# The drain of a two-layer transformer kernel: from a common software pipeline to one written-out list per engine

**Profiler page.** How to read it: one execution, slowest core, us unless ns; L and a number is a source line. 1 busy time by engine, 2 the same in 40 slices (tenths; PEclk the granted TensorE clock), 3 DMA queues, 4 the chain that set the end, 5 groups by cost and what they waited for, 6 DMA issues and landing times.

```text
span 1275.5 us, 24752 instructions
## 1 busy us (share of the span) xinstructions
PE 1130.9 (89%) x8485; PEld 940.2 (74%) x8485; DVE 866.8 (68%) x2092; ACT 486.8 (38%) x1127; POOL 541.8 (42%) x585
## 2 busy tenths in 40 slices
PE   6999998999988999996568889999998999999977
PEld 5898898888887888885457678887864666666644
DVE  4757778777677787868767545765534578888753
ACT  5542333332432433341223333333313556555521
POOL 1111222243243424334332235565663357777764
PEclk9999999999999999996678989999999999999999
DMA  5402010100101010010545768666651000100010
GB/s 168 153 2 92 1 43 1 51 19 27 47 14 56 19 56 19 30 36 18 178 154 167 215 127 172 106 112 106 112 100 50 10 9 26 34 18 18 18 34 17
DMA packets 73089, 84.02 MB, mean 66 GB/s; under 512 B 11768, under 2 KB 63064, under 8 KB 72968
## 3 DMA queue, kind: packets, MB, share of 16 engines
q1 hardware_dynamic: 56040, 60.67, 16.0%
q0 software_dynamic: 14592, 19.41, 9.0%
q10 hardware_dynamic: 2336, 2.36, 0.6%
HBM read 49.83 MB, written 32.58 MB: 65 GB/s over the span
## 4 chain that ended last, share of the span: by engine, by line
PE 44%; DVE 24%; DMA 11%; issue 8%; POOL 6%; ACT 5%; SPq 2%; DVEq 0%; POOLq 0%; ACTq 0%
PE bank L516 4%; PE bank L1503 4%; PE bank L518 4%; PE bank L517 4%; DMA xs<-xg,slot 3%; PE bank L577 3%; PE bank L2017 3%; DMA x_sh<-y_sb,xe 3%; DMA yt<-y_sb,xe 2%; PE bank L1998 2%; DVE at_lo L926 2%; PE bank L1447 2%; PE bank L2032 2%; PE bank L2049 2%; PE bank L565 2%
## 5 line engine op out<-in xcount | busy, mean ns | idle before, releaser
L743 ACT ACTIVATE qk<-bank,b_col 128x256 f32<-128x256 f32 x256 | 107.1, 471 | 217.9 <-PE bank L518 215.5
L416 POOL TENSOR_TENSOR probs<-shifted,rowinv 64x512 f32<-64x512 f32 x64 | 70.9, 1108 | 274.7 <-DVE rowinv L914 208.2
L516 PE MATMUL bank<-xt_hi,w_hi 128*128 128x256 f32 x512 | 152.5, 298 | 5.3 <-DVE w_lo L878 4.9
L517 PE MATMUL bank<-xt_lo,w_hi 128*128 128x256 f32 x512 | 146.2, 286 | 0.0
L518 PE MATMUL bank<-xt_hi,w_lo 128*128 128x256 f32 x512 | 146.1, 285 | 0.0
L759 ACT ACTIVATE at_hi<-bank,b_col 128x256 fp32r<-128x256 f32 x128 | 53.7, 471 | 135.2 <-PE bank L577 135.2
L516 PEld LDWEIGHTS bank<-xt_hi,w_hi 128*128 128x128 f32 x512 | 100.1, 195 | 6.5 <-issue 4.5
L1559 ACT ACTIVATE act_e<-bank 128x176 f32<-128x176 f32 x112 | 35.5, 317 | 176.5 <-PE bank L1449 176.4
L1891 POOL TENSOR_TENSOR k_bd<-qk_bd,bd_mask 128x512 f32<-128x512 f32 x64 | 67.2, 1055 | 79.0 <-PE bank L2017 67.2
L517 PEld LDWEIGHTS bank<-xt_lo,w_hi 128*128 128x128 f32 x512 | 99.9, 195 | 0.0
L518 PEld LDWEIGHTS bank<-xt_hi,w_lo 128*128 128x128 f32 x512 | 99.4, 194 | 0.0
(11 more groups left out here) (305 smaller groups left out, 3175.6 us busy)
## 6 DMA issues: line engine op xcount, KB each, us to landing
xe<-xs SPq DMA_DIRECT2D x80, 136.0 KB, 2.4
e_stage<-w_up SPq DMA_DIRECT2D x18, 352.0 KB
terms<-w_qkv SPq DMA_DIRECT2D x12, 512.0 KB, 5.1
down<-w_down SPq DMA_DIRECT2D x16, 176.0 KB
xs<-zero SPq DMA_DIRECT2D x17, 136.0 KB, 2.3
yt<-zero ACTq DMA_DIRECT2D x1, 2176.0 KB, 8.3
xin<-x SPq DMA_DIRECT2D x8, 256.0 KB, 3.4
terms<-w_o SPq DMA_DIRECT2D x4, 512.0 KB, 4.3
```

Of the source, the lines that this page charges most:

```text
L416: pool.tensor_tensor(probs[r, :, SEQ * s:SEQ * s + SEQ], expd[r, :, :], rowinv[r, :].unsqueeze(2).broadcast_to([SEQ, TC * GH, SEQ]), ALU.m ...
L516: nc.tensor.matmul(out, l_hi, r_hi, start=start, stop=False, skip_group_check=True)
L517: nc.tensor.matmul(out, l_hi, r_lo, start=False, stop=False, skip_group_check=True)
L743: ins = nc.scalar.activation(qk[:, par, hh, o, :], p_proj[hh % 2][:, o * TOK:o * TOK + TOK], ACT.Identity, bias=b_col[:, o, h:h + 1])
```

**Old kernel.**

- time, median of 3 runs: 1281.09 us (1272.28 to 1282.21)
- the profiled execution's own time: 1277.29 us
- its span: 1275.5 us
- mean granted TensorE clock: 0.963 of full speed
- busy: PE / DVE / ACT / POOL: 89% / 68% / 38% / 42%
- chain that ended last: PE / DVE / DMA / issue / POOL / ACT: 44% / 24% / 11% / 8% / 6% / 5%

**Task.**

```python
x = x + attn(_layernorm(x))     # differential attention, then a filter along the sequence and an RMS norm
...
    attn = irfft(rfft(attn1) - lambda_full * rfft(attn2), filtered)  # the kernel: one product with a fixed matrix ("mix")
    attn = attn * rsqrt(mean(attn * attn, axis=-1) + EPS) * rms_weight   # power -0.5 of the mean square
    return attn @ Wout
x = x + xattn(_layernorm(x), ctx)
...
    y = Z + summary                                   # z_sum: normalised row plus a row per sequence
    return (y - mu) / sqrt(var + LN_EPS) * gamma + beta   # y_stats, norm_y; y_sum adds it to x
x = x + ffn(_layernorm(x))
...
    x_q = ternary_quantize(x, TH_X, SC_X)             # x_stats, x_apply
    return einsum('bsd,od->bso', x_q, w_rram)         # xq_transpose, xq_copy, ffn
```

**Change tried.** The common loop ends with step `NBLK - 1`, and every engine gets a list of what is left, in which `a`, `b`, `c` are blocks 5, 6 and 7. In the lists the mixing product of block 7 comes before the output projection of block 6; VectorE clamps its result before the fourth norm's statistics of block 5; GpSimd takes the power of block 7's mean squares before its work for block 6; the additions `z_sum` of blocks 6 and 7 and `y_sum` of blocks 5, 6 and 7 move from GpSimd to VectorE, with beta added to `x` by itself. `zn`, the normalised rows, has two buffers, so `norm_z` waits for the `y_sum` of two blocks back. The fillers of the drain are set anew.

```diff
-                ("rp", [P, TC, 2 * DIM]), ("rq", [P, 2 * DIM]), ("zn", [P, TC, DIM]), ("hi_q", [P, TC, DIM]), ("xa", [P, TC, DIM]),
+                ("rp", [P, TC, 2 * DIM]), ("rq", [P, 2 * DIM]), ("zn", [P, 2, TC, DIM]), ("hi_q", [P, TC, DIM]), ("xa", [P, TC, DIM]),
...
-    for t in range(-1, NBLK + 3):
+    for t in range(-1, NBLK):
         for n, off in (("at", 2), ("wout", 2), ("circ", 1), ("xqt", 3), ("ffn", 3), ("val", -1)):
             if 0 <= t - off < NBLK:
                 PB[n, t - off] = len(PB)
+    for n, back in (("at", 2), ("circ", 1), ("wout", 2), ("xqt", 3), ("ffn", 3), ("at", 1), ("wout", 1), ("xqt", 2),
+                    ("ffn", 2), ("xqt", 1), ("ffn", 1)):
+        PB[n, NBLK - back] = len(PB)
...
-            pool.tensor_tensor(zn[:, :, :], zn[:, :, :], bc[:, :, :], ALU.add).then_inc(S["z_sum"], 1)
+            z = zn[:, b % 2, :, :]
+            pool.tensor_tensor(z, z, bc[:, :, :], ALU.add).then_inc(S["z_sum"], 1)
 
         def y_sum(b):
             pool.wait_ge(S["y_norm"], b + 1)
-            chain(pool.tensor_tensor(zn[:, :, :], zn[:, :, :],
-                                     gamma_r[:, :].unsqueeze(1).broadcast_to([P, TC, DIM]), ALU.mult))
-            chain(pool.tensor_tensor(zn[:, :, :], zn[:, :, :],
-                                     beta_r[:, :].unsqueeze(1).broadcast_to([P, TC, DIM]), ALU.add))
-            pool.tensor_tensor(x4[:, b % 2, :, :], x4[:, b % 2, :, :], zn[:, :, :], ALU.add
+            z = zn[:, b % 2, :, :]
+            chain(pool.tensor_tensor(z, z, gamma_r[:, :].unsqueeze(1).broadcast_to([P, TC, DIM]), ALU.mult))
+            chain(pool.tensor_tensor(z, z, beta_r[:, :].unsqueeze(1).broadcast_to([P, TC, DIM]), ALU.add))
+            pool.tensor_tensor(x4[:, b % 2, :, :], x4[:, b % 2, :, :], z, ALU.add
...
+        a, b, c = NBLK - 3, NBLK - 2, NBLK - 1
+        power(3, a)
+        power(4, a)
+        rms(c, 0)
+        rms(c, 1)
+        power(2, b)
+        power(3, b)
+        power(2, c)
+        power(4, b)
+        power(3, c)
+        power(4, c)
...
-        DRAIN = {("mix", NBLK): 6, ("xqt", NBLK): 8, ("ffn", NBLK): 5, ("at", NBLK + 1): 20,
-                 ("wout", NBLK + 1): 3, ("xqt", NBLK + 1): 20, ("ffn", NBLK + 1): 2,
-                 ("xqt", NBLK + 2): 50, ("ffn", NBLK + 2): 2}
-        for t in range(-1, NBLK + 3):
+        for t in range(-1, NBLK):
...
-                    keep_busy(p_s[0], DRAIN.get(("at", t), 0))
...
+        g, a, b, c = NBLK * NUNIT - 1, NBLK - 3, NBLK - 2, NBLK - 1
+        turn_exp(g)
+        for n in range(3):
+            pv(g - 2 + n)
+        keep_busy(p_s[0], 2)
+        attn_t(b)
+        keep_busy(p_s[0], 5)
+        mix(c)
+        keep_busy(p_s[0], 6)
+        wout(b)
+        keep_busy(p_s[0], 16)
+        xq_transpose(a)
+        keep_busy(p_s[0], 2)
+        ffn(a)
+        keep_busy(p_s[0], 4)
+        attn_t(c)
+        keep_busy(p_s[0], 3)
+        wout(c)
+        keep_busy(p_s[0], 28)
+        xq_transpose(b)
+        keep_busy(p_s[0], 2)
+        ffn(b)
+        keep_busy(p_s[0], 16)
+        xq_transpose(c)
+        keep_busy(p_s[0], 2)
+        ffn(c)
...
-            wait(act, S["y_sum"], b)
-            apply(2, b, x4[:, b % 2], zn, "z_norm")
+            wait(act, S["y_sum"], b - 1)
+            apply(2, b, x4[:, b % 2], zn[:, b % 2], "z_norm")
 
         def norm_y(b):
-            apply(3, b, zn, zn, "y_norm")
+            apply(3, b, zn[:, b % 2], zn[:, b % 2], "y_norm")
...
+        g, a, b, c = NBLK * NUNIT - 1, NBLK - 3, NBLK - 2, NBLK - 1
+        copy_exp(g - 1)
+        copy_exp(g)
+        at_copy(b)
+        norm_y(a)
+        rms(c)
+        square(c)
+        norm_z(b)
+        at_copy(c)
+        norm_y(b)
+        norm_z(c)
+        norm_y(c)
...
+        def z_sum(b):
+            dve.wait_ge(S["z_norm"], b + 1)
+            dve.wait_ge(S["d_bc"], 32 * (b + 1))
+            z = zn[:, b % 2, :, :]
+            nc.vector.tensor_tensor(z, z, bc[:, :, :], ALU.add).then_inc(S["z_sum"], 1)
+
+        def beta_sum(b):
+            x = x4[:, b % 2, :, :]
+            ch(nc.vector.tensor_tensor(x, x, beta_r[:, :].unsqueeze(1).broadcast_to([P, TC, DIM]), ALU.add))
+
+        def y_sum(b):
+            dve.wait_ge(S["y_norm"], b + 1)
+            x, z = x4[:, b % 2, :, :], zn[:, b % 2, :, :]
+            ch(nc.vector.tensor_tensor(z, z, gamma_r[:, :].unsqueeze(1).broadcast_to([P, TC, DIM]), ALU.mult))
+            nc.vector.tensor_tensor(x, x, z, ALU.add).then_inc(S["y_sum"], 1)
...
+        a, b, c = NBLK - 3, NBLK - 2, NBLK - 1
+        beta_sum(a)
+        rms_end(b)
+        scale(c, 1, 0)
+        scale(c, 1, 1)
+        y_sum(a)
+        cut(c)
+        x_stats(a)
+        rms(c)
+        wout(b)
+        z_stats(b)
+        x_apply(a)
+        xq_copy(a)
+        ffn(a)
+        rms_end(c)
+        z_sum(b)
+        y_stats(b)
+        beta_sum(b)
+        wout(c)
+        z_stats(c)
+        y_sum(b)
+        x_stats(b)
+        z_sum(c)
+        y_stats(c)
+        beta_sum(c)
+        x_apply(b)
+        y_sum(c)
+        x_stats(c)
+        xq_copy(b)
+        ffn(b)
+        x_apply(c)
+        xq_copy(c)
+        ffn(c)
```

More of the change, by code:

```diff
@@ L2129, in tensor @@
                 if u == 3 and blocks(t - 2):
-                    keep_busy(p_s[0], DRAIN.get(("wout", t), 0))
                     wout(t - 2)
@@ L2134, in tensor @@
                 if u == 4 and blocks(t - 1):
-                    keep_busy(p_s[0], DRAIN.get(("mix", t), 0))
                     mix(t - 1)
                 if u == 5 and blocks(t - 3):
-                    keep_busy(p_s[0], DRAIN.get(("xqt", t), 0))
                     xq_transpose(t - 3)
                 if u == 6 and blocks(t - 3):
-                    keep_busy(p_s[0], DRAIN.get(("ffn", t), 0))
                     ffn(t - 3)
@@ L2404, in z_stats @@
             norm_stats(2, b, x4[:, b % 2])
+        def z_sum(b):
[11 more added lines that the diff above has]
+            nc.vector.tensor_tensor(x, x, z, ALU.add).then_inc(S["y_sum"], 1)
         def y_stats(b):
             dve.wait_ge(S["z_sum"], b + 1)
-            norm_stats(3, b, zn)
+            norm_stats(3, b, zn[:, b % 2])
         def x_stats(b):
```

**Estimate beforehand.** The drain is bound by the last three blocks' serial chains between engines, not throughput. Savings of 7.1 and 3.3 us sum to 10.4, less about 1 for hand-offs; from 1281.1 (profiled 1277.3) it forecast 1270.5 us, 80% range 1263 to 1276.

**Outcome.** Faster: a run takes 0.55% less time than it did.

The changed kernel took 1269.38 us (median of 20 runs, 1264.3 to 1275.22), the kernel before 1276.1 us in as many (1268.25 to 1282.21): a ratio of 0.9945, 95% interval 0.9925 to 0.9964, or about 7.0 us. Two of the first three runs of before, whose median of 1281.09 us stands above, lay near the top of these. The profiled execution of the changed kernel took a span of 1268.7 us, 6.8 less than the one before.

A forecast was written before the change was run, and what follows sets the result against it.

The forecast's parts named there:

- The step on the order: Drain: last block's mixing product, clamp and power wait behind earlier blocks' work; new lists start the power 7.1 us earlier.
- the last block's tail: From last block's power to last addition: additions move from GpSimd to VectorE, 29.8 us becomes 26.5, 3.3 saved.
- The order on VectorE: Last block's tail: the block before's output and quantising stand ahead of the last block's on VectorE; counted within 3.3 us saved.
- the reading that the granted clock is nine tenths or more: TensorE in the drain: granted clock nine tenths or more, so only order and length of single operations count.
- the projection of 3.59 us: A projection in the old trace that looked as if TensorE ran the drain at its lower level.
- The way to no gain: TensorE runs the new drain at the lower level, 13 us of products and fillers double, ending at 1284 us.
- The hand-offs: Untimed hand-offs in the drain should take about 1 us of the gain back, an estimate.

**Why the prediction was right, and where its sum was not.**

**The main cause.** The kernel became about 7.0 us faster (ratio 0.9945), and its traced drain 7.33 us shorter, because the chain of the last block through mixing, clamp and power comes earlier in the lists of TensorE, VectorE and GpSimd. GpSimd's power for the last block starts 14.13 us after the power of the block before, where it was 21.38. Of these 7.25 us VectorE passes on 5.71: it adds block 5's output before it takes the power's result. From there to the last addition the changed kernel takes 27.48 us instead of 29.10.

**The step on the order was right, and its size too.** The prediction said that the mixing product, the clamp and the power of the last block wait behind work of earlier blocks, and that the new order starts the power 7.1 us earlier; it was 7.25. No single part owns these. With the mixing product and its clamp put back behind the older blocks' work the power started 4.60 us later and the drain grew by 4.8; with only the power put behind the block before it was 3.95 and 3.7; with the additions put back on GpSimd 1.47 and 5.6. The three delays of the power add up to 10.0 us, more than the 7.25, so they overlap, as links of one chain would.

**The step that was mis-sized is the last block's tail:** 3.3 us saved behind the power, measured 0.08. That the additions are cheaper on VectorE was right: 1.26 to 1.27 us each on GpSimd and 0.69 on VectorE, and with the additions back on GpSimd that stretch took 38.96 us. On this point the Trainium skill, GPSIMD Engine Reference, section 4.1 Engine selection, puts two-input elementwise work on VectorE and calls GpSimd about twice as slow; the rows here give 1.8 (1.27 over 0.69). Up to the end of the last of these operations the changed kernel is 5.0 us shorter. It then lost 3.0 us on VectorE, whose list has block 6's copy, the wait for its feed-forward product and the addition of the result ahead of block 7's quantising, and 1.9 us on TensorE, where the last transpose stands behind sixteen fillers (products that nobody reads).

About half of that is the clock. In the new order TensorE had 9.68 us to bridge between the last projection and block 6's transpose, where it was 4.96. It stood idle for 3.65 us, its granted clock fell from 1.00 to 0.50, and at 1.2 GHz block 6's product took 2.72 instead of 1.47 us and the sixteen fillers 4.90, on which the last transpose waited. With more fillers before and behind block 6's transpose, and nothing else changed, the clock stayed at 1.00 and 2.49 us came back; with four fillers fewer ahead of the last transpose besides, another 0.66. The stretch was then 31.68 us, 3.23 less than before the change: the forecast's 3.3. The order on VectorE, which the prediction had named, still cost 1.76 us there, and the forecast holds with it. So the step that failed is the reading that the granted clock is nine tenths or more in the drain and may be left out of the sum. It was read from the old trace in slices of 32 us. That trace, too, has a stretch near the lower level, the one of the projection of 3.59 us that the prediction noticed; the chain that ended last did not pass through TensorE there. The granted clock is third from the end:

```profile
1246.00:1250.00 4.00, 3.93 (x11) 2.94 (x12) 0.50 (x2) 0.00 (x0) 3.31 (x3) 0.58 0.00 0
```

**The way to no gain** that the prediction named, the lower clock throughout, came true in part: it held for about 10 us (some 1250.6 to 1260.8 by the windows' means) and cost 2.5 us, not 13. Both output projections took 1.97 us, at the full clock.

**The hand-offs** between engines were set at about 1 us, an estimate; none are needed to close the sum: the two counts of 7.1 and 3.3 us meet 7.25 and, at the full clock, 3.23.

**The time itself,** 1270.5 us forecast and 1269.38 measured, is nearer than the steps deserve, by luck. The steps came to 9.4 us off the time before: 1271.7 us from the median of three runs, 1281.1, and 1267.9 from the profiled execution, 1277.3; the forecast lies between. The twenty runs of before have 1276.1, and the gain is 7.0. A start that was too high and a gain that was too large cancel.

**What to carry to other kernels.**

In a drain look for the longest operation that the last block needs, here a power of 5.8 us on GpSimd, and follow back what it stands behind on each engine. Then ask when its result is taken: here 5.71 of the 7.25 us by which it came earlier got past VectorE. Every link that is left late takes much of the gain back, here 3.7 to 5.6 of 7.3 us. A new order also moves the idle times of an engine with a clock that falls. The fillers that came with this order were too few around one transpose (2.5 us) and too many ahead of another (0.7 us), so count them again in the trace of the changed kernel. Read the clock in windows of a few us around the change, not in the page's slices.

**What the hardware showed.**

TensorE's clock does not go by the length of one gap alone. In the changed kernel it fell some 2.2 us after the last product, in a gap of 3.65 us (an estimate: fillers end 1248.38, mean clock 0.64 in 1250 to 1252). With eight fillers instead of sixteen, a difference that comes only later in the program, the same gap of 3.65 us passed at 1.00 and the clock fell in the next one. In the kernel before it fell near 1246, with no gap over 1.60 us in the ten us ahead of that. With the mixing product late, TensorE idled 4.04 us at a granted clock of 1.00 throughout and fell only as the next products came. The windows of the run with eight fillers (first line) and of the one with the mixing product late, the granted clock again third from the end:

```profile
1244.80:1248.45 3.65, 0.00 (x0) 0.00 (x1) 3.35 (x10) 0.70 (x2) 1.64 (x3) 1.00 0.00 0
...
1224.90:1228.90 4.00, 0.00 (x0) 0.00 (x0) 0.88 (x2) 0.00 (x0) 3.92 (x4) 1.00 0.00 0
1228.90:1231.00 2.10, 2.09 (x7) 1.11 (x8) 0.60 (x1) 1.57 (x3) 0.20 (x2) 0.53 0.00 0
```

The same sixteen fillers took 3.91, 4.90, 5.14 and 5.30 us in four kernels that met them at the lower level, as the clock came back sooner or later. The Trainium skill, TensorE: Matmul & The Clock Gate, Part 1, says that the throttled state is the default and activity releases it, which agrees with the fillers that ended it here at 1260.8. Equal work in a drain that leaves such gaps open thus differed here by up to 1.4 us in its fillers and by 1.25 us in a feed-forward product, which a hand count from durations at one level does not give.
